# Routing outputs of two expert layers by scatter, and finding a token limit bit by bit

## The chip, the cores and the metric

One core of a Trainium2 chip runs the whole program in one launch. The metric is the device time of an execution in microseconds (us). The engines are TensorE (PE; PEld is its weight load), VectorE (DVE), ScalarE (ACT), GpSimd (POOL) and SyncE (SP), which only issues transfers and waits.

## The reference

The model is a decoder of four layers on 16 sequences of 64 tokens with 128 features, in float32. Each layer has self attention (or a substitute), cross attention and a feed-forward, twelve blocks in a row, each added to x. Two of the feed-forwards are mixtures of experts, and the change is in them.

Layer 1: the softmax of `flat @ Wgate` over 8 experts, the best 2 per token; an expert takes its first 256 tokens by position; its output, a GELU layer with biases b1 and b2, is multiplied by the gate and added to the token.

Layer 2, from the reference:

```python
_, topi = jax.lax.top_k(scores, K)                    # 16 experts, 2 per token
capacity = math.ceil(N * K / n_experts * 1.25)        # 160
def per_expert(gid, w1, w3, w2):
    ...
    wm = jnp.where(assigned, w_tok, -jnp.inf)         # this expert's tokens, with their logit
    vals, idx = jax.lax.top_k(wm, capacity)           # at most 160, the largest logits
    xs = flat[idx]
    y = _swiglu(xs, w1, w3, w2) * jnp.where(valid, vals, 0.0)[:, None]
    return (idx, y)
out = jnp.zeros_like(flat).at[idxs.reshape(-1)].add(ys.reshape(-1, Dx))
shared = jax.vmap(lambda w1, w3, w2: _swiglu(flat, w1, w3, w2))(sw1, sw3, sw2)
out = out + shared.mean(0)                            # two shared experts on all tokens
```

## The kernel before

The tokens lie in 8 tiles of 128 (token on partition, feature along the row). X holds the running sum; XN a normalized tile set; HT, QT, KT and CT feature-major copies; BIG, EXTRA and ROOM are work areas. The program is a row of phases. `phase(...)` opens a block in which each engine has its own instruction list; all engines meet at its end, and the next phase starts only then. Within a phase the order is that of each engine's list, and semaphores order the engines among each other.

An expert layer is `normalize`, `route`, `sparse_experts`. `route` computes the logits, the two best experts per token and, in layer 2 ("logit"), the limit: the masked logits are transposed to 16 rows of 1024 (line 811), copied twice, and twenty rounds of `max` and `match_replace` (lines 908 and 909) strike out the 160 largest of each row; the result is transposed back (line 837). Beside that search PE, ACT and POOL compute the two shared experts and experts 0 and 1 densely on all tokens (lines 822 to 866). `slots` then numbers the tokens within their experts and writes INDEX (a row in DRAM for each token and choice) and SHARE (the gate). In `sparse_experts` POOL scatters XN by INDEX to `xs` in DRAM (16 indirect transfers of 128 rows, line 988), SP reads the experts' slots back (line 1003), PE, ACT and DVE run the experts one after the other on slots, DVE copies an output (line 1097), SP stores it to `ys` (line 1007), and after the last store POOL gathers 16 times by INDEX (line 994) and DVE adds share times gathered row to X (line 1116). Layer 1 runs 8 experts of 256 slots, layer 2 the other 14 of 160. The bias b2 of layer 1 comes in by a matmul of a row of ones (line 1047).

The slot tables must be zero where no token lands. `zero_tables` (line 2165) lets POOL clear EXTRA and store it four times to DRAM in the first `normalize` of the program, beside the statistics. ACT issues the loads of most expert weights when `sparse_experts` starts (lines 1064, 1138 and 1164).

Of the kernel before, what the change touches and what calls it, by code (L numbers as in the profile page):

```python
# [18 lines left out]
F32 = mybir.dt.float32  # L19
BF16 = mybir.dt.bfloat16  # L20
# [11 lines left out]
MAGIC = 12582912.0  # L32
NEVER = -3.0e38
# [30 lines left out]
    ("token", 8), ("slot1", 8), ("slot2", 14),  # L64
]

# [14 lines left out]
def shape_constants():  # L81
# [32 lines left out]
    c["slot2"] = np.tile(np.arange(14) * 160 + 1, (P, 1))  # L114
# [26 lines left out]
def decoder_kernel(nc, d, out, first=0, last=12):  # L141
# [19 lines left out]
    with ctx:  # L161
# [5 lines left out]
        XN = sb("XN", [P, TILES, P])  # L167
# [16 lines left out]
        SHARE = sb("SHARE", [P, 2, TILES])  # L184
        INDEX = sb("INDEX", [P, 2 * TILES], mybir.dt.uint32)
# [22 lines left out]
        tables_zeroed = nc.alloc_semaphore("tables_zeroed")  # L208
        xs1_dram = nc.dram_tensor("xs1_dram", (4096, P), F32).ap()
        ys1_dram = nc.dram_tensor("ys1_dram", (4096, P), F32).ap()  # L210
        xs2_dram = nc.dram_tensor("xs2_dram", (4288, P), F32).ap()
        ys2_dram = nc.dram_tensor("ys2_dram", (4288, P), F32).ap()
# [534 lines left out]
        def route(srcT, wg, E, K, kind, capacity):  # L747
# [11 lines left out]
            RED = BIG[1][:, 2048:2048 + TILES]  # L759
            MASKB = BIG[1][:, 2304:2304 + n // 2].bitcast(BF16).rearrange("p (t e) -> p t e", t=TILES)  # L760
            WM = BIG[2][0:16, 0:TOK]
            WR = BIG[2][0:16, TOK:2 * TOK]
            KEPT = BIG[2][0:16, 2 * TOK:3 * TOK]
            W8 = BIG[2][0:16, 3 * TOK:3 * TOK + 8]
            TAKEN, LEAST = -3.2e38, NEVER
# [3 lines left out]
            rounds = capacity // 8  # L769
            CHUNKS = 2  # L770
            PAIRS = (E, 0)
            columns = 2 * CHUNKS * P

            SW = [[BIG[0][:, 2560 + i * columns:2560 + (i + 1) * columns] for i in range(3)],
                  [QT[:, 0:columns], QT[:, columns:2 * columns], KT[:, 0:columns]]]
            SHID = [BIG[3][:, c * TOK:(c + 1) * TOK] for c in range(2 * CHUNKS)]
            SGATE = [EXTRA[:, c * TOK:(c + 1) * TOK] for c in range(2 * CHUNKS)]
            STEPS = 4 * CHUNKS
            with phase("logits", "scored", "vec", "masked", "counted", "turned", "kept", "back",
                       "sloaded", "smade", "sacted", "sgated", "sout", "ssaved") as (block, s):  # L780
                if kind == "logit":
                    @block.sync
                    def _(sp):
                        for W, unit in zip(SW, PAIRS):
                            for dst, name in zip(W, ("L2f_w1", "L2f_w3", "L2f_w2")):
                                sp.dma_start(dst, d[name][:, unit * CHUNKS * P:unit * CHUNKS * P + columns])\
                                    .then_inc(s["sloaded"], 16)

                    @block.gpsimd
                    def _(pool):  # L790
                        for c in range(4 * CHUNKS):
                            hid, gate = SHID[c % (2 * CHUNKS)], SGATE[c % (2 * CHUNKS)]
                            pool.wait_ge(s["sacted"], 2 * c + 2)
                            pool.tensor_tensor(hid, hid, gate, ALU.mult).then_inc(s["sgated"], 1)

                @block.tensor
                def _(pe):
# [3 lines left out]
                    pe.wait_ge(s["masked"], 1)  # L801
                    if kind != "logit":

                        for t in range(TILES):
                            for b in range(t + 1):
                                mm = pe.matmul(before[:, t, :], (upperb if b == t else onesb)[:, :], MASKB[:, b, :],
                                               start=b == 0, stop=b == t)
                        mm.then_inc(s["counted"], 1)
                    else:
                        for t in range(TILES):  # L810
                            mm = pe.transpose(PS[0:16, 2 + t // 4, (t % 4) * P:(t % 4 + 1) * P], PROB[:, t, :], ident)
                        mm.then_inc(s["turned"], 1)
                        pe.wait_ge(s["sloaded"], 96)
                        for pair, W in enumerate(SW):
                            for n in range(STEPS):
                                c, h = n // 2, n % 2
                                if n >= 2:
                                    pe.wait_ge(s["sacted"], pair * STEPS + n - 1)
                                elif pair == 1:
                                    pe.wait_ge(s["ssaved"], 1)  # L820
                                for k in range(2):
                                    mm = pe.matmul(PS[:, 4 + 2 * h + k, :], W[k][:, c * P:(c + 1) * P],
                                                   srcT[:, h * HALF:(h + 1) * HALF], start=True, stop=True)
                                mm.then_inc(s["smade"], 1)
                            pe.wait_ge(s["sgated"], (pair + 1) * 2 * CHUNKS)

                            for first in (range(2) if pair == 1 else range(1)):
                                mine = range(first * CHUNKS, (first + 1) * CHUNKS) if pair == 1 else range(2 * CHUNKS)
                                for t in range(TILES):
                                    for c in mine:  # L830
                                        mm = pe.matmul(PS[:, 4 + 2 * first + t // 4, (t % 4) * P:(t % 4 + 1) * P],
                                                       SHID[c][:, t * P:(t + 1) * P], W[2][:, c * P:(c + 1) * P],
                                                       start=c == mine[0], stop=c == mine[-1])
                            mm.then_inc(s["sout"], 1)
                        pe.wait_ge(s["kept"], 1)
                        for t in range(TILES):
                            mm = pe.transpose(before[:, t, :], KEPT[:, t * P:(t + 1) * P], ident[0:16, 0:16])
                        mm.then_inc(s["back"], 1)
                        pe.wait_ge(s["masked"], 2)
                        order = PS[:, 2, 0:TILES * E].rearrange("p (t e) -> p t e", t=TILES)  # L840
                        for t in range(TILES):
                            for b in range(t + 1):
                                mm = pe.matmul(order[:, t, :], (upperb if b == t else onesb)[:, :], MASKB[:, b, :],
                                               start=b == 0, stop=b == t)
                        mm.then_inc(s["counted"], 1)
# [1457 lines left out]
```

## Time and profile before

| | us |
|---|---|
| median of 3 runs | 1660.84 (1656.63 to 1662.38) |
| profiled execution, its own time | 1660.78 |
| its span, first to last instruction | 1658.9 |
| mean granted TensorE clock | 0.813 of 2.4 GHz |

In the profile PE is busy for 1149.5 us (69% of the span), PEld 808.4, DVE 824.6, ACT 565.7, POOL 291.9. L12 is line 12 of the kernel above. A line of the timeline gives start, duration, engine, line, operation, output and input with their shapes, how many were merged, and in brackets how long the engine had been idle and what ended that.

### The profile page before, as it was taken

How to read it: one execution, taken by the hardware profiler on the slowest of the kernel's cores; microseconds unless marked ns; L12 is line 12 of the kernel's file. 1: busy time of each engine (PE TensorE's matmuls, PEld its weight loads, DVE VectorE, ACT ScalarE, POOL GpSimd, SP SyncE). 2: the span in 40 equal slices, each digit the busy share in tenths (PEclk: the TensorE clock that was granted, in tenths of full speed). 3: DMA queues.
4: the chain of work that ended last, by engine and by line, in shares of the span. 5: the costliest groups of instructions: out<-in, count | busy, mean ns of one | idle time of the engine just before them, and what ended most of it. 6: DMA issues, size and time to landing. Idle time of an engine off the chain costs nothing. (4 is left out here: it accounts for less than half of the span.)

```text
span 1658.9 us, 31626 instructions
## 1 busy us (share of the span) xinstructions
PE 1149.5 (69%) x13181; PEld 808.4 (49%) x13181; DVE 824.6 (50%) x1992; ACT 565.7 (34%) x967; POOL 291.9 (18%) x265
## 2 busy tenths in 40 slices
PE   2187699887977777583646776345888888886851
PEld 2065444354754444452434544342667666664531
DVE  1675433455544543454014679134555565663657
ACT  1153323234333222342212532114444444433441
POOL 1012000022020000011230122331333323320200
PEclk9687799968589998776776878575999999998875
DMA  7000176200000000002210010611000000000000
GB/s 285 1 1 15 47 192 192 83 1 1 1 2 2 2 2 2 1 1 79 84 42 0 2 39 0 193 46 65 2 2 2 2 2 2 2 2 1 2 1 13
DMA packets 30656, 58.63 MB, mean 35 GB/s; under 512 B 4329, under 2 KB 18409, under 8 KB 29746
## 3 DMA queue, kind: packets, MB, share of 16 engines
q1 hardware_dynamic: 20402, 34.56, 7.2%
q10 hardware_dynamic: 7488, 13.52, 2.2%
q0 software_dynamic: 2624, 8.52, 1.4%
q8 instruction: 105, 1.72, 0.4%
q14 instruction: 37, 0.30, 0.1%
HBM read 47.18 MB, written 9.40 MB: 34 GB/s over the span
## 5 line engine op out<-in xcount | busy, mean ns | idle before, releaser
L566 POOL TENSOR_TENSOR BIG<-KT,CS 128x512 f32<-128x512 f32 x64 | 64.5, 1039 | 541.8 <-SPq L157 476.1
L654 DVE TENSOR_REDUCE BIG<-PS 128x16 f32<-128x1024 f32 x64 | 78.4, 1225 | 100.0 <-PE PS L604 98.8
L700 ACT ACTIVATE BIG<-BIG 128x1024 f32<-128x1024 f32 x64 | 67.6, 1056 | 69.4 <-DVE BIG L655 68.8
L628 PE MATMUL PS<-VD,BIG 128*64 128x18 f32 x2048 | 83.2, 226 | 8.4 <-ACT BIG L694 7.9
L628 PEld LDWEIGHTS PS<-VD,BIG 128*64 128x64 f32 x2048 | 77.7, 157 | 20.8 <-issue 17.6
L615 PE MATMUL PS<-CS,BIG 128*128 128x128 f32 x512 | 85.5, 322 | 0.0
L694 ACT ACTIVATE BIG<-PS 128x512 f32<-128x512 f32 x128 | 71.5, 595 | 37.6 <-PE PS L615 36.5
L1336 DVE TENSOR_TENSOR BIG<-BIG 128x1024 f32<-128x1024 f32 x32 | 39.2, 1226 | 82.9 <-ACT BIG L1328 82.9
L655 DVE TENSOR_TENSOR BIG<-PS,BIG 128x1024 f32<-128x1024 f32 x64 | 78.4, 1225 | 2.2
L615 PEld LDWEIGHTS PS<-CS,BIG 128*128 128x128 f32 x512 | 72.9, 169 | 7.0 <-issue 3.8
L296 PE MATMUL PS<-CS,XN 128*128 128x128 f32 x80 | 22.7, 465 | 76.4 <-DVE XN L289 76.4
L604 PE MATMUL PS<-BIG,QT 32*64 32x256 f32 x1024 | 56.9, 503 | 24.5 <-POOL BIG L566 16.3
L1625 PE MATMUL PS<-BIG,HT 128*128 128x512 f32 x128 | 66.5, 656 | 3.5 <-ACT BIG L1753 3.5
L1308 PE MATMUL PS<-HT,BIG 128*128 128x512 f32 x128 | 60.1, 593 | 2.2 <-PEq L157 2.2
L1298 PE MATMUL PS<-BIG 128*128 128x512 f32 x128 | 60.4, 594 | 1.3 <-DVE BIG L1336 1.3
L1328 ACT ACTIVATE BIG<-PS 128x1024 f32<-128x1024 f32 x32 | 32.8, 1024 | 80.4 <-PE PS L1308 80.4
L1753 ACT ACTIVATE BIG<-PS 128x512 f32<-128x512 f32 x64 | 38.1, 597 | 52.4 <-PE PS L1625 52.4
L296 PEld LDWEIGHTS PS<-CS,XN 128*128 128x128 f32 x80 | 14.6, 182 | 83.7 <-DVE XN L289 78.6
L1414 PE MATMUL PS<-WT,BIG 128*16 128x128 f32 x504 | 27.1, 288 | 33.6 <-DVE BIG L1460 33.1
L988 POOL DMA_INDIRECT xs_dram<-XN,INDEX x32 | 31.1, 971 | 91.3 <-issue 91.3
L1641 PE MATMUL PS<-BIG,EXTRA 64*64 64x64 f32 x1280 | 47.0, 219 | 0.0
L1775 ACT ACTIVATE EXTRA<-PS 128x256 f32<-128x256 f32 x64 | 24.6, 384 | 65.7 <-PE PS L1641 63.0
(419 smaller groups left out, 2604.2 us busy)
## 6 DMA issues: line engine op xcount, KB each, us to landing
BIG<-gates_dram SPq DMA_DIRECT2D x64, 256.0 KB, 4.0
WT<-weights_dram ACTq DMA_DIRECT2D x1, 4685.5 KB
BIG<-L2f_w_dram ACTq DMA_DIRECT2D x36, 128.0 KB, 3.7
BIG<-L0f_w_dram SPq DMA_DIRECT2D x16, 256.0 KB, 3.3
BIG<-L1f_w_dram ACTq DMA_DIRECT2D x12, 256.0 KB, 8.0
ys_dram<-EXTRA POOLq DMA_DIRECT2D x2, 1024.0 KB, 17.6
BIG<-L3a_w_dram SPq DMA_DIRECT2D x1, 2048.0 KB, 8.1
xs_dram<-EXTRA POOLq DMA_DIRECT2D x1, 1152.0 KB, 14.8
```

The costliest lines, as they stand in the source:

```text
L566: pool.tensor_tensor(KM[t], KT[:, t * P:(t + 1) * P].unsqueeze(1).broadcast_to([P, GROUPS, P]), cst("gmask").unsqueeze(2).broadcast_to([P, ...
L604: mm = pe.matmul(PS[q, g, 0:256].rearrange("p (r k) -> p r k", r=4), QT[rows, t * P + b * SEQ:t * P + (b + 1) * SEQ], KM[t][rows, :, q], s ...
L615: mm = pe.transpose(PS[:, 4 + half, (j % 4) * P:(j % 4 + 1) * P], EX[t % 3][:, j * P:(j + 1) * P], ident)
L628: mm = pe.matmul(mixed[q, 2 * j:2 * j + 2, :], PT[t % 2][:, j, q], VD[:, PER * t + b, j, :, :], start=True, stop=True)
L654: c.step(dve.tensor_reduce(m, S, AX.X, ALU.max))
L655: dve.tensor_tensor(four(EX[t % 3]), S, m.unsqueeze(3).broadcast_to([P, 4, 4, SEQ]), ALU.subtract)\
L694: act.activation(PT[t % 2][:, 4 * half:4 * half + 4, :], PS[:, 4 + half, :].rearrange("p (j q) -> p j q", j=4), ACT.Copy)\
L700: act.activation(EX[t % 3], EX[t % 3], ACT.Exp).then_inc(s["exped"], 1)
L1298: pe.matmul(PS[:, 6 + h, :], W2[u][:, c * P:(c + 1) * P], HID[c % 2][:, h * HALF:(h + 1) * HALF], start=False, stop=False, skip_group_chec ...
L1308: mm = pe.matmul(PS[:, 2 * (c % 2) + h, :], W1[unit % 2][:, c * P:(c + 1) * P], HT[:, h * HALF:(h + 1) * HALF], start=True, stop=True)
L1625: pe.matmul(PS[:, 6 + t % 2, :], HT[:, t * P:(t + 1) * P], W4[:, bass.ts(h, HALF)], start=True, stop=True).then_inc(s["projected"], 1)
L1641: mm = pe.matmul(corner(bank, rows, t), blocks(left)[rows, t, :], blocks(right)[rows, t, :], start=True, stop=True)
```

## The change

- The limit of 160 is no longer struck out by maxima. The smallest logit that is kept is found as a bit pattern, two bits a round, for all 16 experts at once: DVE compares all logits with three candidates for each expert, PE adds the comparisons over all tokens with a matrix of ones (so that every partition has the count), and DVE picks the digit. Sixteen rounds and a first one for the sign. Ties are numbered in order of tokens.
- All sixteen experts of layer 2 run on slots; the dense products of experts 0 and 1 are gone. The two shared experts move into `sparse_experts`, as `dense`, while the tokens are scattered.
- A slot's row has 130 columns (ROW): the token's features, the number of the row in `ys` to which its output belongs, and its share. DVE multiplies an expert's output by the share and POOL scatters it to `ys`, which has one row for each token and choice. At the end SP and ACT read `ys` by plain transfers and DVE adds it to X in four halves.
- `slots` becomes `label` and moves from `route` to the start of `sparse_experts`; the first choice's scatters start before the second's numbers are made. `rename` rewrites a token's number and share between its two scatters.
- The weights are loaded by SP in `route` and, for layer 2's experts 7 to 15, at the start of `sparse_experts`. b2 is loaded to all partitions and added by DVE.
- `zero_tables` is gone; SP fills the tables from arrays in DRAM during the second block.

In `l0_attn` and in `l0_xattn`'s list of SP:

```diff
-            normalize(X, XN, HT, 1e-5, beside=zero_tables)
+            normalize(X, XN, HT, 1e-5)
...
                     sp.dma_start(REL[:, :, :, :], d["rel"]).then_inc(s["rel"], 16)
+                    for xs, ys, slots in ((xs1_dram, ys1_dram, d["slots1"]), (xs2_dram, ys2_dram, d["slots2"])):
+                        sp.dma_start(flat(xs[2 * TOK:, :]), flat(slots)).then_inc(tables_ready, 16)
+                        sp.dma_start(flat(ys[0:2 * TOK, :]), flat(d["nothing"])).then_inc(tables_ready, 16)
                     sp.wait_ge(s["rel"], 16)
```

In `route`, PE's list for layer 2:

```diff
+                        for i in range(2 + len(DIGITS)):
+                            pe.wait_ge(s["tried"], i + 1)
+                            if i <= len(DIGITS):
+                                m = E if i in (0, len(DIGITS)) else 3 * E
                                 for t in range(TILES):
+                                    mm = pe.matmul(PS[:, 2, 0:m], onesb[:, :], COUNTED[:, 0:m // E, t, :],
+                                                   start=t == 0, stop=t == TILES - 1)
+                            else:
+                                for t in range(TILES):
+                                    for b in range(t + 1):
+                                        pe.matmul(PS[:, 1, 2 * E * t:2 * E * (t + 1)], (upperb if b == t else onesb)[:, :],
+                                                  SPLIT[:, b, :, :], start=b == 0, stop=b == t)
...
+                            mm.then_inc(s["summed"], 1)
```

In `route`, DVE's list for layer 2:

```diff
-                        for r in range(rounds):
-                            c.step(dve.max(W8, WR))
-                            c.step(dve.match_replace(WR, W8, WR, TAKEN))
...
+                        for i, b in enumerate(DIGITS):
+                            m = 1 if b < 0 else 3
+                            c.step(dve.tensor_tensor(COUNTED[:, 0:m, :, :], PROB.unsqueeze(1).broadcast_to([P, m, TILES, E]),
+                                                     threes(CAND)[:, 0:m, :].unsqueeze(2).broadcast_to([P, m, TILES, E]),
+                                                     ALU.is_ge))
+                            dve.sem_inc(s["tried"], 1)
+                            if i + 1 < len(DIGITS):
+                                c.mark(dve.tensor_tensor(threes(NEXT).bitcast(UINT), threes(CAND).bitcast(UINT), bits(i + 1),
+                                                         ALU.bitwise_xor))
+                            dve.wait_ge(s["summed"], i + 2)
+                            if b >= 0:
+                                c.step(dve.tensor_scalar(SEL, total, float(capacity), float(2 ** b), ALU.is_ge, ALU.mult))
...
+                                    c.step(dve.tensor_reduce(DIGIT.bitcast(INT), SEL.rearrange("p (j e) -> p e j", j=3),
+                                                             AX.X, ALU.add))
+                                c.step(dve.tensor_tensor(threes(CAND).bitcast(UINT), threes(NEXT).bitcast(UINT),
+                                                         DIGIT.bitcast(UINT).unsqueeze(1).broadcast_to([P, 3, E]),
+                                                         ALU.bitwise_xor))
```

In `sparse_experts`, POOL's list, and the fetch that SP (k = 0) and ACT (k = 1) end with:

```diff
+                    pool.wait_ge(tables_ready, 64)
+                    pool.wait_ge(s["labelled"], 1)
                     for t in range(TILES):
+                        pool.indirect_dma_start(xs, place(INDEX[:, t:t + 1]), XNR[:, t, :], None).then_inc(s[first[t]], 16)
+                    pool.wait_ge(s["labelled"], 2)
+                    for t in range(TILES):
+                        pool.wait_ge(s["renamed"], 2 * t + 2)
+                        pool.indirect_dma_start(xs, place(INDEX[:, TILES + t:TILES + t + 1]), XNR[:, t, :], None)\
+                            .then_inc(s["second"], 16)
+                    for e in range(E):
+                        pool.wait_ge(s["kept"], 2 * e + 2)
+                        for b in range(2):
+                            pool.indirect_dma_start(ys, place(XS[e][0:rows, b, P:P + 1].bitcast(UINT)),
+                                                    YS[e % ring][0:rows, b, :], None).then_inc(s[back[e]], 16)
+
+                def fetch(eng, k):
+                    for e in range(E):
+                        eng.wait_ge(s[back[e]], 32)
+                    for h in range(2):
+                        at = k * TOK + h * HALF
+                        eng.dma_start(G[k][:, 4 * h:4 * h + 4, :], ys[at:at + HALF, :].rearrange("(t p) f -> p t f", p=P))\
+                           .then_inc(s[moved_in[2 * k + h]], 16)
```

In `sparse_experts`, DVE's list:

```diff
+                    label(dve, c, E, table, s["labelled"])
+                    def rename(t):
+                        dve.wait_ge(s[first[t]], 16)
+                        dve.tensor_scalar(XNR[:, t, P:P + 1].bitcast(UINT), cst("token")[:, t:t + 1], float(TOK), None,
+                                          ALU.add).then_inc(s["renamed"], 1)
+                        dve.tensor_copy(XNR[:, t, P + 1:P + 2], SHARE[:, t:t + 1]).then_inc(s["renamed"], 1)
...
                     def keep(e):
                         dve.wait_ge(s["ymade"], e + 1)
+                        if e >= ring:
+                            dve.wait_ge(s[back[e - ring]], 32)
...
+                        for b in range(2):
+                            dve.tensor_scalar(y[:, b, :], o[:, b, :], XS[e][0:rows, b, P + 1:P + 2], None, ALU.mult)\
+                               .then_inc(s["kept"], 1)
```

In `l2_ffn`, DVE's part of `dense`:

```diff
+            def shared_sums(dve, s, rename):
+                for i in range(8):
+                    c, h = i // 2, i % 2
+                    dve.wait_ge(s["dacted"], i + 1)
+                    a = SHID[c][:, h * HALF:(h + 1) * HALF]
+                    dve.tensor_tensor(a, a, PS[:, 3 + 2 * h, :], ALU.mult).then_inc(s["dgated"], 1)
+                    rename(i)
```

The shared experts' products wait on PE for the gate of two products earlier (`dgated`), their down products for all eight gates, and experts follow them in PE's list. A ring of four buffers holds outputs on their way to `ys`.

## Rows read from the trace of the kernel before

**Rows 1.** Table of stretches: busy us and count by engine, granted clock, DMA share, GB/s.

```profile
15.80:32.80 17.00, 0.00 (x0) 0.00 (x0) 0.00 (x0) 0.00 (x0) 0.00 (x0) 1.00 0.91 382
779.00:803.00 24.00, 0.11 (x1) 0.11 (x2) 0.00 (x0) 0.00 (x0) 15.61 (x16) 0.50 0.65 229
968.40:1037.80 69.40, 50.33 (x244) 32.63 (x244) 63.09 (x99) 18.39 (x33) 18.81 (x8) 0.87 0.00 0
```

**Rows 2.** Timeline around the end of the program's first normalize, POOL and ACT.

```profile
13.75 0.56 POOL L2170 DMA_DIRECT2D ys_dram<-EXTRA  x1
...
32.81 1.91 ACT L318 ACTIVATE BIG<-HT 128x2048 f32<-128x2048 f32 x1 [17.06 <-PEq L157]
```

**Rows 3.** DMA view of the first 40 us: a queue's packets, MB, share; an issue's landing.

```profile
q0 software_dynamic: 576, 4.33, 25.6%
...
ys_dram<-EXTRA POOLq DMA_DIRECT2D x2, 1024.0 KB, 17.6
```

**Rows 4.** Timeline of layer 1's experts, from the kept mask to the end.

```profile
773.41 0.23 DVE L945 SCALAR_TENSOR_TENSOR BIG<-PS,BIG 128x64 f32<-128x64 f32 x1
...
798.43 0.96 POOL L988 DMA_INDIRECT xs_dram<-XN,INDEX  x1 [0.30 <-issue]
800.68 3.97 SPq L1003 DMA_DIRECT2D EXTRA<-xs_dram  x8
...
847.15 0.42 DVE L1097 COPY EXTRA<-PS 128x256 f32<-128x256 f32 x1 [2.58 <-PE PS L1049]
...
871.37 0.35 DVE L1116 SCALAR_TENSOR_TENSOR X<-BIG,SHARE,X 128x128 f32<-128x128 f32 x1
```

**Rows 5.** Timeline of PE over one expert of layer 1.

```profile
819.41 1.89 PE L1030 MATMUL PS<-KT,BIG 128*128 128x256 f32 x8
...
821.45 0.48 PE L1047 MATMUL PS<-BIG,CS 1*128 1x128 f32 x2
...
821.86 1.16 PE L1049 MATMUL PS<-BIG 128*128 128x128 f32 x8
...
824.36 1.89 PE L1030 MATMUL PS<-KT,BIG 128*128 128x256 f32 x8
```

**Rows 6.** Timeline of DVE in layer 2's routing and experts.

```profile
967.97 0.29 DVE L900 TENSOR_TENSOR BIG<-BIG 128x128 f32<-128x128 f32 x1
...
1026.01 0.29 DVE L914 TENSOR_TENSOR BIG<-BIG,PS 128x128 f32<-128x128 f32 x1 [0.96 <-PE PS L837]
...
1027.79 0.25 DVE L956 TENSOR_SCALAR BIG<-CS 128x8 f32<-128x8 f32 x2 [1.03 <-PE PS L843]
...
1032.96 4.36 DVE L925 SCALAR_TENSOR_TENSOR X<-PS,GATE,X 128x128 f32<-128x128 f32 x16
...
1092.22 0.42 DVE L1097 COPY EXTRA<-PS 80x256 f32<-80x256 f32 x1 [0.46 <-PE PS L1049]
...
1094.33 0.42 DVE L1097 COPY EXTRA<-PS 80x256 f32<-80x256 f32 x1 [0.46 <-PE PS L1049]
...
1097.16 0.42 DVE L1097 COPY EXTRA<-PS 80x256 f32<-80x256 f32 x1 [0.46 <-PE PS L1049]
...
1121.16 0.35 DVE L1116 SCALAR_TENSOR_TENSOR X<-XR,SHARE,X 128x128 f32<-128x128 f32 x1
```

**Rows 7.** Groups by line and shape: count, busy us, mean ns, idle before them.

```profile
L662 DVE RECIPROCAL BIG<-PS 128x16 f32<-128x16 f32 x64 | 16.0, 251 | 29.1 <-PE PS L628 29.1
...
L822 PE MATMUL PS<-HT,QT 128*128 128x512 f32 x32 | 14.0, 595 | 1.1 <-ACT XR L865 1.1
...
L831 PE MATMUL PS<-BIG 128*128 128x128 f32 x64 | 9.0, 313 | 3.6 <-POOL BIG L794 3.6
...
L895 DVE TENSOR_TENSOR BIG<-BIG 128x512 f32<-128x512 f32 x1 | 0.7, 693 | 0.0
```

**Rows 8.** Landing times, us from issue: scatters of line 988, loads of line 1003.

```profile
DMA to landing us min/median/max: 2.2/4.1/6.5
...
EXTRA<-xs_dram SPq DMA_DIRECT2D x8, 128.0 KB, 2.4
```

More of the change, by code:

```diff
@@ L19 @@
 F32 = mybir.dt.float32
+UINT = mybir.dt.uint32
+INT = mybir.dt.int32
 BF16 = mybir.dt.bfloat16
@@ L768, in route @@
             before = PS[:, 1, 0:n].rearrange("p (t e) -> p t e", t=TILES)
[L769 to L781, printed above, removed]
+            COUNTED = BIG[2][:, 0:3 * n // 2].bitcast(BF16).rearrange("p (j t e) -> p j t e", j=3, t=TILES)
+            SPLIT = BIG[2][:, 1024:1024 + n].bitcast(BF16).rearrange("p (t k e) -> p t k e", t=TILES, k=2)
+            CAND, NEXT, SEL = (BIG[2][:, 2048 + 64 * i:2048 + 64 * i + 3 * E] for i in range(3))
+            DIGIT = BIG[2][:, 2304:2304 + E]
+            with phase("logits", "scored", "vec", "masked", "counted", "tried", "summed") as (block, s):
+                if prefetch is not None:
                     @block.sync
                     def _(sp):
[L784 to L794, printed above, removed]
+                        prefetch(sp)
                 @block.tensor
@@ L835, in _ @@
[L835 to L844, printed above, removed]
@@ L966, in slots @@
-            c.step(dve.tensor_copy(INDEX[:, :].rearrange("p (k t) -> p k t", k=2), MISS))
-            for k in range(2):
-                c.step(dve.tensor_tensor(HIT, V, wide(SLOT[:, k, :]), ALU.is_equal))
-                c.step(dve.tensor_tensor(HIT, HIT, gate, ALU.mult))
-                c.step(dve.tensor_reduce(SHARE[:, k, :], HIT, AX.X, ALU.add))
-        def sparse_experts(E, rows, chunks, gated, weights, weight_loads, xs, ys, XS, YS, XT, HID, G, gain, shift, bias,
-                           prelude, b2):
+            number(1, SHARE[:, :])
@@ L974, in sparse_experts @@
+        def sparse_experts(E, rows, chunks, gated, weights, loaded, table, xs, ys, XS, YS, XT, HID, G, gain, shift, bias, b2,
+                           early, dense=None):
             n = 2 * rows
-            loaded = [f"loaded{e}" for e in range(E)]
+            ring = len(YS)
             slots_in = [f"slots{e}" for e in range(E)]
-            mixed = [f"mixed{t}" for t in range(TILES)]
-            with phase("scattered", "stored", "turned", "moved", "made", "acted", "ready", "ymade", "kept", "summed",
-                       "b2", *loaded, *slots_in, *mixed) as (block, s):
+            back = [f"back{e}" for e in range(E)]
+            first = [f"first{t}" for t in range(TILES)]
+            moved_in = [f"moved_in{k}{h}" for k in range(2) for h in range(2)]
+            with phase("labelled", "vec", "renamed", "second", "turned", "moved", "made", "acted", "ready", "ymade", "kept",
+                       "summed", "dmade", "dacted", "dgated", "dout", "dadded",
+                       *slots_in, *back, *first, *moved_in) as (block, s):
@@ L1010, in _ @@
+                    fetch(sp, 0)
                 @block.tensor
                 def _(pe):
+                    if dense is not None:
+                        dense[0](pe, s)
                     def turn_slots(e):
@@ L1063, in _ @@
                 def _(act):
-                    weight_loads(act, s, range(2, E))
+                    if dense is not None:
+                        dense[1](act, s)
                     def move(e):
@@ L1157, in weights, with load @@
+            SHID = [ROOM[:, c * TOK:(c + 1) * TOK] for c in range(4)]
             def weights(e):
-                a = (e % 5) * 768
-                return [BIG[e // 5][:, a + i * 256:a + (i + 1) * 256] for i in range(3)]
-            def loads(eng, s, which):
+                b, at = homes[e]
+                return [BIG[b][:, at + i * 256:at + (i + 1) * 256] for i in range(3)]
+            def load(sp, which):
                 for e in which:
                     for name, buf in zip(names, weights(e)):
-                        eng.dma_start(buf, d[name][:, (e + 2) * 256:(e + 3) * 256]).then_inc(s[f"loaded{e}"], 16)
```

347 lines of the change are left out of this document (188 added, 159 removed).

## The prediction

> **What bounds the kernel now.** I read the page first: one core, every block of the decoder in a row, no engine busy for more than 69% of the span, so what an edit is worth has to be read from the stage that it touches. The table of stretches then shows where hardly anything but one chain runs [rows 1]. From 15.8 to 32.8 us no engine does anything while the DMA engines are 0.91 busy. From 968.4 to 1037.8 VectorE is busy for 63.09 of 69.4 us: the limit of 160 tokens for each expert is found there by twenty rounds of eight maxima. Between 779 and 803 only POOL works. The timeline shows such stretches around both blocks of experts: in the feed-forward of decoder layer 1 the last scatter of tokens starts at 798.43 and only then SP reads slots, and after the last output copy at 847.15 everything waits for stores and sixteen gathers until 871.72 [rows 4]; in that of layer 2 the same tail runs from 1097.16 to 1121.51 [rows 6]. I call the two L1 and L2, as the code does.
>
> **The start.** POOL's last zero fill is issued at 13.75 and lands a median of 17.6 us after its issue, so at about 31.4; ScalarE, idle since 15.75, goes on at 32.81 [rows 2, 3]. No instruction of normalize waits for the fills; the end of its phase does, by this reading, because POOL ends the phase with its own transfers outstanding. SP's and ACT's loads were outstanding across the end of the first phase and did not hold it. The change takes the fills off POOL. The next phase should start some 0.5 us after 15.75: -16.6 us. The other reading is that the loads themselves hold the phase; then only the fills' 4.33 MB go, at 382 GB/s, and it is -11.3 [rows 1, 3]. I take the first since the idle ends 1.4 us after POOL's landing.
>
> The new fills (four transfers, about 4.5 MB) go to SP's queue behind the load of REL in the second block. Their cover is long: the first scatter is 640 us later. SP waits there for REL alone, which was issued first; I take +0.5, between 0 and 3.5 us if the five transfers share the engines evenly.
>
> **L1, ahead of the experts.** Weights are now issued by SP in route (17 issues of about 0.5 us [rows 4], hidden under the 10 us that route takes) and no longer compete with the scatters. VectorE's numbering moves into the next phase, and POOL starts when the first eight indices stand, about ten small VectorE instructions (2.5 us by the 0.2 to 0.3 us that such ones take [rows 6]) after a phase start of about 774.3, 0.5 us behind the kept mask [rows 4]: 776.9. Sixteen scatters at 0.96 + 0.30 us [rows 4] give a last start at 795.9 against 798.43. The second eight each wait for the first's landing (2.2 to 6.5 us [rows 8]) and two small VectorE instructions; ten us lie between them, so this wait is covered. Rows are 520 bytes instead of 512; POOL's issue, not the transfers, sets the pace there. SP reads slots at 798.2 instead of 800.68: -2.5.
>
> **L1, the experts.** One expert takes 4.95 us on PE, and PE has no gap [rows 5]. The two pairs of bias matmuls, 0.41 us each from one start to the next, go; the bias is added by VectorE, which is nearly idle. Eight times 0.82: -6.6. That leaves 4.13 us a round; POOL, with two scatters per expert, needs 2.53.
>
> **L1, the tail.** Before: 847.15 to 871.72, 24.6 us. After: bias and two products by the share on VectorE (1.0), two scatters of POOL (0.1 + 1.26, and 2.25 from the start of the last to SP's answer, as 798.43 to 800.68 [rows 4]), then four fetches of 256 KB. These move 1 MB in 512-byte rows, as the eight slot loads did, which took 3.97 us of issue and 2.4 of landing [rows 4, 8], 5.5 us when two queues issue them, and three halves of X at 0.69 behind them [rows 7]: 7.7. Sum 12.3, so -12.3. L1 together: -21.4.
>
> **L2, the search.** It replaces everything between 968.3 and 1026.0 [rows 6]: the transposition, two copies, 20 rounds of MAX8 and MATCH_REPLACE and the way back, 57.7 us. New: a first count, 15 rounds with three candidates, one with one. A round is a comparison of 128x384 (0.56, between 0.29 for 128x128 and 0.69 for 128x512 [rows 6, 7]), eight bf16 matmuls with the semaphores both ways, and three small instructions that depend on each other, the first from PSUM (0.25 [rows 7], then 0.22 twice, plus 0.03 each). For PE's part no row has the shape: 36 such matmuls with 16 columns left VectorE idle for 1.03 us [rows 6]; eight with 48 columns lie between a third of that and all of it, 0.35 to 1.05; I take 0.75. That is 2.12 a round, 31.8 for 15, 34.5 with the two short rounds: the search ends at 1002.8. Splitting ties, 44 ordering matmuls and seven more VectorE instructions of 0.29 cost 5.0, to 1007.8; the numbering and the additions into X that ended at 1037.32 [rows 6] are no longer there. The two dense experts and the shared one that ran on PE, ACT and POOL were hidden under the old search; taking them away is worth nothing by itself, but the shared one now needs another cover.
>
> **L2, scatter beside the shared expert.** Phase start 1008.3, first index at 1011.2, last scatter start at 1030.3, slots in SBUF at 1034.5. PE meanwhile has eight pairs of 128x512 products (14.0 us at 2.4 GHz, 2.6 more since the granted clock falls to 0.50, 1.2 GHz, where PE does next to nothing, as between 779 and 803 us [rows 1], and so I expect it after the search), the last gate (1.3) and 9.0 us of down products [rows 7]: 27.1, to 1035.4. VectorE's wait for landed scatters sits between the gates, but scatters come every 1.26 us and gates every 1.75. So the shared expert is covered all but 0.9 us, and it is what ends last. ACT is free for it because 36 load issues left its queue; SP's 27 load issues (13 us) end before the scatters do. Expert 0 starts at 1035.4 instead of 1062.5, on a warm clock.
>
> **L2, the experts and the tail.** PE's round is 2.11 us [rows 6]. Each expert now has two scatters on POOL. No row has one with 80 indices; with 128 it takes 1.26 [rows 4]. If they scale with the indices, 0.9, PE stays the bound; if not, 2.53 a round, and the ring of four outputs makes VectorE and PE follow POOL. The bounds are 2.11 and 2.53; I take 2.53, the only row there is. First output scattered at 1041.3 (two rounds and the first turn), 31 scatters later 1080.7, landed 1082.9, fetched and added 1090.6. Against 1121.5: -30.9; with PE as the bound 1084.0, -37.5.
>
> **Sum.** -16.6 + 0.5 - 21.4 - 30.9 = -68.4, against the profiled execution's own 1660.78 us (span 1658.9); that is the median of the three runs, 1660.84, within 0.1. Forecast 1592 us. Differences under 0.3%, 5 us, I count as none.
>
> **The rivals.**
> The start gives only 11.3: 1598. Against it speaks the landing time above; for it, that all DMA traffic also ends then.
> The scatters of 80 rows are shorter and PE keeps the pace: 1586. Nothing in the trace decides it.
> The rounds of the search are dearer, every one a chain over VectorE and PE with small instructions: at 2.9 us each, with PE's wait at 1.05 and the odd access patterns at half as much again, 15 x 0.8 = 12 us, 1604.
> Slower than before: each scatter of expert outputs keeps POOL until it has landed, 1.26 + 2.25 = 3.5 us instead of 1.26. L2 would end at 1041.3 + 31 x 3.5 + 2.3 + 7.7 = 1159.8, 38.3 later than before, and L1 at 874.4, 2.7 later; with the start's 16.1 gained the time is 1686. It decides from 2.96 us per scatter, where 46 of them eat up the whole gain. Against it: 15 scatters of the old kernel followed each other at 1.26 while landing took up to 6.5 [rows 4, 8]. For it: in those stretches VectorE did nothing, and the new scatters run beside its gates and products.
> The Trainium skill speaks for this rival: SBUF — State Buffer, section "SBUF: two separate sides", says that a VectorE instruction in a two-port mode locks GpSimd out while it writes descriptors, so that a transfer of about 620 ns becomes about 3100. By that figure a scatter takes an estimated 3.7 us and the time would be about 1695. No run here shows it yet, and the products by the share are short and in L2 read PSUM, so I give it little.
> That the change does nothing: the idle start and the search are removed by construction, so only the scatters at 2.9 to 3.1 us could cancel them.
>
> **Chances.** Forecast 0.50; start at 11.3, 0.18; shorter scatters 0.12; dearer rounds 0.13; serial scatters 0.05; cancelled 0.02. The range reaches from the shorter scatters with a little more, 1578, to dearer rounds together with the smaller start and a late rel load, 1612; the last two cases and some 0.12 of the others stay out. Faster 0.93, same 0.02, slower 0.05.
>
> **What would show it.** Right: the second phase starts near 16.5; no MAX8 on 16x1024; the search about 34 us from the last masked score to the split; the first slots read within 1 us of the shared expert's last product; bias matmuls gone and 4.1 us per expert in L1; POOL without a gap through L2's experts; 12 us from the last expert's output to the end. Wrong: POOL's idle between scatters labelled with anything other than the output it waits for, VectorE waiting for a landed scatter between gates, or a search round over 2.6 us.

## The result, and the profile after

| | before | after |
|---|---|---|
| median of 4 runs, us | 1661.55 (1656.63 to 1662.38) | 1583.82 (1571.24 to 1587.7) |
| ratio | | 0.9525, interval 0.9469 to 0.9581 |
| profiled execution, its own time | 1660.78 | 1587.7 |
| its span; mean granted clock | 1658.9; 0.813 | 1585.8; 0.809 |

The kernel is 4.75% faster. Both kernels' times move by over 1% with TensorE's granted clock (after: 1587.7 us at 0.809, 1571.24 at 0.824; before, in a later run, 1637.13 at 0.83), so what follows compares stages of traces, not single times.

Profile against profile the span is 73.1 us shorter; the forecast's sum was 68.4. By stretches, each from the first instruction of one stage to that of the next:

| stretch | before | after | change | forecast |
|---|---|---|---|---|
| start to the second phase | 32.8 | 16.2 | -16.6 | -16.6 |
| layer 0's self attention | 85.2 | 87.0 | +1.8 | 0 |
| layer 0's cross attention, to POOL's first product behind REL | 16.0 | 16.8 | +0.8 | +0.5 |
| on to layer 1's kept mask | 639.4 | 639.3 | 0 | 0 |
| L1, to the next phase | 99.1 | 75.9 | -23.3 | -21.4 |
| layer 2's attention, to the masked logits | 95.7 | 97.6 | +1.9 | 0 |
| L2, to the next phase | 155.3 | 118.1 | -37.2 | -30.9 |
| the rest | 535.3 | 534.8 | -0.5 | 0 |

The start, on the timeline of ScalarE in the kernel after. Before, the second of these rows had 17.06 us of idle time ahead of it [rows 2]:

```profile
15.18 0.60 ACT L322 ACTIVATE HT<-PS 128x512 f32<-128x512 f32 x1 [0.43 <-PE PS L310]
16.22 1.91 ACT L332 ACTIVATE BIG<-HT 128x2048 f32<-128x2048 f32 x1 [0.44 <-PEq L166]
```

L1 in the kernel after, on the timeline, from the kept mask to the next phase:

```profile
759.37 0.21 DVE L932 SCALAR_TENSOR_TENSOR BIG<-PS,BIG 128x64 f32<-128x64 f32 x1
...
782.74 0.96 POOL L991 DMA_INDIRECT xs_dram<-XNR,INDEX  x1 [0.30 <-issue]
785.11 3.97 SPq L1015 DMA_DIRECT2D EXTRA<-xs_dram  x8
...
807.15 1.95 PE L1059 MATMUL PS<-BIG,ROOM 128*128 128x128 f32 x16
808.93 1.89 PE L1042 MATMUL PS<-KT,BIG 128*128 128x256 f32 x8
...
821.90 0.42 DVE L1132 TENSOR_TENSOR EXTRA<-PS,BIG 128x256 f32<-128x256 f32 x1 [0.84 <-PE PS L1059]
...
825.12 0.96 POOL L996 DMA_INDIRECT ys_dram<-EXTRA  x1 [0.30 <-issue]
827.44 0.91 SPq L1004 DMA_DIRECT2D HT<-ys_dram  x2
...
833.46 1.29 DVE L1156 TENSOR_TENSOR X<-X,ROOM 128x512 f32<-128x512 f32 x2
835.22 1.28 ACT L315 ACT_TABLE_LOAD   x1 [16.05 <-PEq L166]
```

From the mask to the first read of slots it is 25.7 us (27.3 before), from there to the last output 36.8 (46.5), from there to the next phase 13.3 (25.4) [rows 4]: -1.5, -9.7 and -12.1. The last output is ready 1.78 us after the one before it, so its scatters queue on POOL; 2.3 us pass until SP sees the last landed, 3.8 until the first quarter of `ys` is there.

L2 in the kernel after, on the timeline: one round of the search, its end, the scatters, the first and last outputs, the tail:

```profile
932.53 0.29 DVE L860 TENSOR_TENSOR BIG<-BIG 128x128 f32<-128x128 f32 x1
...
934.07 0.56 DVE L879 TENSOR_TENSOR BIG<-BIG 128x384 bf16<-128x384 f32 x1
934.74 0.37 PEld L808 LDWEIGHTS PS<-BIG,onesb 128*128 128x128 bf16 x8 [1.25 <-DVEq L882]
934.74 0.50 PE L808 MATMUL PS<-BIG,onesb 128*128 128x48 bf16 x8 [1.16 <-DVEq L882]
934.77 0.21 DVE L884 TENSOR_TENSOR BIG<-BIG,CS 128x48 uint32<-128x48 uint32 x1
935.28 0.21 DVE L888 TENSOR_SCALAR BIG<-PS 128x48 f32<-128x48 f32 x1 [0.30 <-PE PS L808]
935.52 0.21 DVE L890 TENSOR_REDUCE BIG<-BIG 128x16 int32<-128x48 f32 x1
935.76 0.21 DVE L892 TENSOR_TENSOR BIG<-BIG 128x48 uint32<-128x48 uint32 x1
936.01 0.56 DVE L879 TENSOR_TENSOR BIG<-BIG 128x384 bf16<-128x384 f32 x1
...
964.17 0.17 DVE L897 TENSOR_TENSOR BIG<-BIG 128x16 uint32<-128x16 uint32 x1
...
987.89 7.41 PE L1220 MATMUL PS<-KT,ROOM 128*128 128x128 f32 x64 [1.41 <-DVE ROOM L1236]
...
991.84 0.96 POOL L991 DMA_INDIRECT xs_dram<-XNR,INDEX  x1 [0.30 <-issue]
994.33 7.15 SPq L1015 DMA_DIRECT2D EXTRA<-xs_dram  x15
...
996.25 0.36 PE L1029 MATMUL PS<-CS,EXTRA 80*128 80x80 f32 x2 [0.95 <-DMA EXTRA<-xs_dram]
...
1002.19 0.92 POOL L996 DMA_INDIRECT ys_dram<-ROOM,EXTRA  x1 [9.39 <-DVE ROOM L1136]
1003.41 0.91 POOL L996 DMA_INDIRECT ys_dram<-ROOM,EXTRA  x1 [0.30 <-issue]
...
1039.66 0.91 POOL L996 DMA_INDIRECT ys_dram<-ROOM,BIG  x1 [0.31 <-issue]
1041.88 0.93 SPq L1004 DMA_DIRECT2D HT<-ys_dram  x2
...
1047.66 1.29 DVE L1156 TENSOR_TENSOR X<-X,XR 128x512 f32<-128x512 f32 x2
```

A round takes 936.01 - 934.07 = 1.94 us. Expert 0 (996.25) waits for its slots 0.95 us after the last shared product. From 1002.19 to 1039.66 POOL scatters 32 times at 1.21 us with only its issue gap of 0.30 between: it is busy or issuing all the time, and the experts follow it. Against the trace before [rows 6], where expert 0 starts at 1062.45, from the masked logits to expert 0 it is 63.4 us (94.2 before), from there to VectorE's last output at 1032.23 36.0 for 16 experts (34.7 for 14), and from there to the next phase 18.7 (26.4), of which POOL's queue of scatters takes the first 7.4.

The two stretches that grew without being touched, the one in layer 0's and the one in layer 2's self attention. The columns are the stretch, its length, busy time and count of PE, PEld, DVE, ACT and POOL, granted clock, DMA share, GB/s. Kernel before:

```profile
62.80:92.80 30.00, 12.33 (x155) 9.27 (x156) 12.06 (x13) 8.18 (x11) 10.33 (x9) 0.64 0.00 1
878.50:890.60 12.10, 5.78 (x20) 3.04 (x20) 2.57 (x3) 3.90 (x4) 0.00 (x0) 0.78 0.00 0
```

Kernel after:

```profile
46.20:76.20 30.00, 11.83 (x109) 8.78 (x110) 11.22 (x11) 6.91 (x8) 10.32 (x9) 0.50 0.00 1
841.20:855.00 13.80, 7.51 (x20) 4.67 (x20) 2.57 (x3) 3.87 (x4) 0.00 (x0) 0.62 0.00 1
```

In the second pair PE has the same 20 instructions, and they take 7.51 us instead of 5.78: the granted clock is 0.62 in place of 0.78, nearer 1.2 GHz. In the first it is 0.50 throughout in place of 0.64. The work of the stage is the same (552 matmuls in each trace), and where the clock rises in it differs between executions: layer 0's self attention took 87.0 us in this trace and 84.4 to 88.4 in the ten of the runs below, at a mean granted clock of 0.76 or 0.77 where it took under 85 and 0.72 to 0.74 where it took over 87.

### The profile page after: what moved, and what is told of

The parts are those of the page before. It is cut to its first block and busy times, and to the rows that moved or that the text cites. A ratio compares the mean times of both kernels' runs of the same rounds, so it can differ in the third digit from the quotient of the medians.

```text
span 1585.8 us, 31819 instructions
## 1 busy us (share of the span) xinstructions
PE 1126.9 (71%) x13217; PEld 794.2 (50%) x13217; DVE 803.2 (51%) x2069; ACT 553.1 (35%) x946; POOL 282.4 (18%) x268
## 3 DMA queue, kind: packets, MB, share of 16 engines
q0 software_dynamic: 2560, 4.49, 0.9%
## 5 line engine op out<-in xcount | busy, mean ns | idle before, releaser
L310 PE MATMUL PS<-CS,XNR 128*128 128x128 f32 x80 | 22.7, 465 | 64.3 <-DVE XNR L303 64.3
L310 PEld LDWEIGHTS PS<-CS,XNR 128*128 128x128 f32 x80 | 14.6, 183 | 71.4 <-DVE XNR L303 66.3
L1984 DVE TENSOR_TENSOR BIG<-BIG,PS 128x256 f32<-128x256 f32 x64 | 27.0, 421 | 40.0 <-PE PS L1724 38.5
```

## The experiments

**Who issues the fills.** The four fills back in the first `normalize`, once on SP's queue, once on POOL's (`beside=fill`); `aside` does in SP's list what `beside` does in POOL's:

```diff
...
         def l0_attn(counted):
-            normalize(X, XN, HT, 1e-5)
+            normalize(X, XN, HT, 1e-5, aside=fill)
...
                     sp.dma_start(REL[:, :, :, :], d["rel"]).then_inc(s["rel"], 16)
-                    flat = lambda a: a.rearrange("(p r) f -> p (r f)", p=P)
-                    for xs, ys, slots in ((xs1_dram, ys1_dram, d["slots1"]), (xs2_dram, ys2_dram, d["slots2"])):
-                        sp.dma_start(flat(xs[2 * TOK:, :]), flat(slots)).then_inc(tables_ready, 16)
-                        sp.dma_start(flat(ys[0:2 * TOK, :]), flat(d["nothing"])).then_inc(tables_ready, 16)
```

> The changed kernel with its four table fills (4.5 MB, from DRAM to DRAM) issued by SP in the first normalize again, where POOL issued fills in the kernel before; the second block's load of REL then stands alone on SP's queue. Theory of the forecast (POOL's own outstanding transfers held the end of that phase): SP's don't, so the second phase starts at 16.2 us as in the changed kernel, and the rel phase is 0.5 us shorter at most. Rival (all traffic must end before the phase does, whoever issued it): the fills' bytes are back in the way, 4.5 MB at 382 GB/s, the second phase starts about 11.7 us later, near 28. Second question: the changed kernel has lost 2.6 us of the 16.6 between the start and layer 1's experts; if the fills beside REL took them, they come back here; if TensorE's granted clock did, they don't.

> The same four fills in the first normalize, issued by POOL. Theory of the forecast: POOL's transfers hold the phase until they have landed, and the second phase starts some 15 us or more after 16.2 (32.8 in the kernel before, whose POOL issued its last fill at 13.75; here there is no memset ahead of them, so the issue is earlier and the landing may be too: 28 to 35). Rival (traffic, not the queue): the second phase starts where it starts with SP as the issuer, within 1 us.

ScalarE's timeline with the fills on SP:

```profile
15.78 1.91 ACT L337 ACTIVATE BIG<-HT 128x2048 f32<-128x2048 f32 x1 [0.44 <-PEq L166]
```

and with the fills on POOL:

```profile
34.26 1.91 ACT L332 ACTIVATE BIG<-HT 128x2048 f32<-128x2048 f32 x1 [18.49 <-PEq L166]
```

The same 4.49 MB, the same stage, and the next phase starts 18.5 us apart. With SP the DMA engines go on at 417 GB/s from 16 to 32 us while the next phase computes. So neither the loads nor the traffic held the phase; POOL's own transfers did, and the change owes its 16.6 us to taking them off that queue, not to moving them to the second block. Whether the chip or the code that ends a block waits for POOL's transfers, no run shows. In the second block they cost 0.7 to 0.8: from REL's issue to POOL's first product it is 4.84 us after, 4.14 with the fills first on SP, 4.00 before. The other 1.8 us of layer 0 lie ahead of the second block, so the fills can't have taken them. The times were 1564.57 us with SP at a granted clock of 0.827, 1600.54 with POOL at 0.817. Of the 17.5 us between them that the start does not explain, 15.9 lie in one later stretch with the same 3057 matmuls in both: 256.9 us at a granted clock of 0.91 with SP (from 384.6), 272.8 at 0.84 with POOL (from 404.9).

**Half of the output scatters.**

```diff
-                        for b in range(2):
+                        for b in range(1):
                             pool.indirect_dma_start(ys, place(XS[e][0:rows, b, P:P + 1].bitcast(UINT)),
                                                     YS[e % ring][0:rows, b, :], None).then_inc(s[back[e]], 16)
...
```

> The changed kernel without the scatter of the second half of every expert's output (those tokens' shares are left out of the sum), in both layers. If POOL's scatters set the pace of layer 2's experts, as the forecast took it (2.53 a round against 2.11 of PE; the trace of the changed kernel has 2.42), the experts fall to PE's 2.11 and the last scatter comes 15 x 0.31 + 1.2 = 5.9 us earlier; layer 1, where PE sets the pace and only the last two outputs queue on POOL, gains 1.2 to 2.5. Together -7 to -8 us. Rival (PE or the landing of outputs sets the pace): only the last scatter of each layer goes, -2.4 us.

POOL's timeline in the middle of layer 2's experts:

```profile
998.15 0.90 POOL L996 DMA_INDIRECT ys_dram<-ROOM,EXTRA  x1 [1.20 <-DVE ROOM L1136]
1000.26 0.91 POOL L996 DMA_INDIRECT ys_dram<-ROOM,EXTRA  x1 [1.21 <-DVE ROOM L1136]
```

POOL now waits for each output, and a round is PE's 2.11 us. From the first to the last output scatter layer 2 takes 30.5 us instead of 37.5 (37.5 to 37.6 in the three traces of the kernel after), layer 1 23.9 instead of 25.9: -7.0 and -2.0, of which 1.2 and 1.3 are the last scatter itself, which this kernel leaves out. POOL's issue sets the pace of layer 2's experts, at 2.42 a round, where the forecast took 2.53. The whole took 1573.13 us at 0.816.

**The bias by matmul again.**

```diff
+                            if b2 is not None:
+                                pe.matmul(o, cst("ones")[0:1, 0:rows], b2[0:1, e * P:(e + 1) * P], start=True, stop=False)
                             for c in range(chunks):
                                 mm = pe.matmul(o, hid(e, c)[:, b * rows:(b + 1) * rows], W[:, c * P:(c + 1) * P],
-                                               start=c == 0, stop=c == chunks - 1)
+                                               start=c == 0 and b2 is None, stop=c == chunks - 1)
...
```

> The changed kernel with layer 1's bias b2 put back on PE (a matmul of a row of ones ahead of each half's four products), and VectorE's addition gone. Forecast's term: 0.82 us per expert, so a round of 3.73 + 0.82 = 4.55. By the difference of the two traces (4.95 before, 3.73 after) the pair costs 1.22 and the round is 4.95 again; then the last output comes 8 x 1.22 = 9.8 us later. Behind it 1.5 to 2 us come back in either case, because the last two outputs no longer queue on POOL and VectorE's addition (0.42) is gone from the tail: layer 1 longer by 5 us (forecast's term) or by 8 (traces).

VectorE's products by the share, one pair for each expert, have the distance of a round:

```profile
778.67 0.61 DVE L1136 TENSOR_SCALAR EXTRA<-PS,EXTRA 128x128 f32<-128x128 f32 x2 [4.34 <-PE PS L1061]
783.62 0.61 DVE L1136 TENSOR_SCALAR EXTRA<-PS,EXTRA 128x128 f32<-128x128 f32 x2 [4.34 <-PE PS L1061]
```

4.95 us, as before the change. From the first to the last output scatter layer 1 takes 33.8 instead of 25.9, +7.9, the size that the traces gave and not the forecast's (1572.56 us at 0.832). The forecast read 0.41 us for a pair off the starts; the bias matmuls cost half as much again, because without them the sixteen products run as one block: 1.78 us from their first start to the next expert (807.15 to 808.93 after), where the two blocks with their pairs took 2.91 [rows 5], 1.13 of the 1.22 us. What in the two blocks makes them dearer was not tried.

**One bit a round.**

```diff
-DIGITS = list(range(29, 0, -2)) + [-1]
+TRIED = 1
+DIGITS = list(range(30, 0, -1)) + [-1]
...
```

> The changed kernel with the limit found one bit a round: 30 rounds with one candidate and the last one, instead of 15 with three. If a round is the chain that the rows of the changed kernel show (comparison 0.56, PE's turn 0.65 from its end to VectorE's next, three small instructions at 0.24), a round with one candidate is its last round's kind: comparison 0.29, turn 0.54, three at 0.20, 1.43 us; the search is 30 x 1.43 against 15 x 1.94, 13.9 us longer. Rival one: rounds have a fixed price, whatever their width (1.94): 29 us longer. Rival two: VectorE's columns set it, and a third of the candidates costs a third: 30 x 0.65, 9.6 us shorter.

VectorE's timeline, one round:

```profile
965.42 0.18 DVE L889 TENSOR_SCALAR BIG<-PS 128x16 f32<-128x16 f32 x1 [0.21 <-PE PS L809]
965.63 0.17 DVE L891 TENSOR_REDUCE BIG<-BIG 128x16 int32<-128x16 f32 x1
965.84 0.17 DVE L893 TENSOR_TENSOR BIG<-BIG 128x16 uint32<-128x16 uint32 x1
966.05 0.29 DVE L880 TENSOR_TENSOR BIG<-BIG 128x128 bf16<-128x128 f32 x1
966.49 0.18 DVE L885 TENSOR_TENSOR BIG<-BIG,CS 128x16 uint32<-128x16 uint32 x1
966.87 0.18 DVE L889 TENSOR_SCALAR BIG<-PS 128x16 f32<-128x16 f32 x1 [0.21 <-PE PS L809]
```

1.45 us a round, and 45.9 us instead of 31.5 from the masked logits to the limit: +14.4 (1592.72 us at 0.819). The rounds are the chain that the rows add up to; a round that tries a third of the candidates saves only a quarter.

**Without the shared experts.**

```diff
...
-                           (shared_products, shared_curves, shared_sums))
+                           (lambda pe, s: None, lambda act, s: None, renames))
```

> The changed kernel without layer 2's two shared experts (their part of the sum is left out), so that PE does nothing while tokens are scattered. Forecast's reading (their chain ends last, by 0.9 us): expert 0 starts 0.9 us earlier. Reading of the changed kernel's trace (expert 0 waits for its slots, 0.95 us after the last shared product): expert 0 starts at the same distance from the first scatter. In both readings PE comes to the experts from an idle 25 us; if that lowers its granted clock to 1.2 GHz as in layer 1's scatters, the first two experts take twice 2.1 us and the first output is scattered 2 to 4 us later, so that the work left out makes layer 2 longer; if POOL's pace then absorbs it, nothing is left of it at the end of the layer but that start.

Two stretches of its table, with PE's granted clock third from the end:

```profile
967.50:990.00 22.50, 0.00 (x0) 0.00 (x0) 5.89 (x38) 0.00 (x0) 14.41 (x16) 0.50 0.67 199
...
998.00:1002.00 4.00, 3.61 (x17) 3.33 (x16) 0.97 (x2) 1.04 (x3) 0.00 (x0) 0.50 0.65 146
```

Expert 0 starts 4.6 us after the last scatter of tokens, 4.4 with the shared experts: they are covered, and it is the slots that end last. But PE comes to the experts at 1.2 GHz, and the first output is scattered 14.1 us after the last scatter of tokens, where it was 10.4, 11.9 and 10.4 in the three traces of the kernel after. Nothing takes that back, since POOL's pace is fixed behind it: from that scatter of tokens to the next phase it is 63.0 instead of 59.1, 61.0 and 59.4. The other runs here that keep the shared experts and two scatters of 80 rows for each expert lie between 59.2 and 61.8. Work left out made this part of the layer 1.2 to 3.9 us longer, in one trace (1589.68 us at 0.803).

The shared experts do not always keep the clock up. In the second trace of the kernel after, expert 0 starts at 991.3 and the granted clock falls behind it, with the shared products done just before:

```profile
991.00:995.00 4.00, 2.94 (x15) 2.50 (x16) 0.49 (x1) 1.05 (x3) 0.00 (x0) 0.75 0.76 171
995.00:999.00 4.00, 4.00 (x30) 4.00 (x30) 1.22 (x4) 1.23 (x4) 0.40 (x1) 0.83 0.61 144
```

From expert 0's start to the first output it takes 5.9 us in six traces with the shared experts, 7.3 to 7.6 in three where the clock falls there, and 9.5 without them. The kernel before was in the last case: PE was busy for 0.05 us from 1037.8 to 1062.5, and the next 7.5 us, its first slotted experts, were granted 0.50.

**Longer rows in the tail**, with the fills first on SP, beside the kernel after on the same chip:

```diff
-    c["token"] = np.arange(TILES)[None, :] * P + p[:, None]
+    c["token"] = p[:, None] * TILES + np.arange(TILES)[None, :]
...
-                        eng.dma_start(G[k][:, 4 * h:4 * h + 4, :], ys[at:at + HALF, :].rearrange("(t p) f -> p t f", p=P))\
+                        mine = ys[k * TOK:(k + 1) * TOK, :].rearrange("(p t) f -> p t f", t=TILES)
+                        eng.dma_start(G[k][:, 4 * h:4 * h + 4, :], mine[:, 4 * h:4 * h + 4, :])\
...
-                        sp.dma_start(XS[e][0:rows, :, :], xs[at:at + n, :].rearrange("(b r) f -> r b f", b=2))\
+                        sp.dma_start(XS[e][0:rows, :, :], xs[at:at + n, :].rearrange("(r b) f -> r b f", b=2))\
```

> The changed kernel itself, beside the next one on the same chip: 4 to 6% under the kernel before. Its two tails are the measure for the next: from the last output scatter's start to the end of the last addition 9.3 us in layer 2.

> Three edits in one: the fills are issued by SP in the first normalize; a token's row in the table of outputs is 8 times its partition plus its tile, so that SP and ACT read 2 KB in a row for each partition where they read four rows of 512 bytes; and a slot's two rows lie together, 1040 bytes instead of twice 520. Fills: the rel phase is 0.7 us shorter (4.14 instead of 4.84 from REL's issue to POOL's first instruction). Rows: if the count of rows sets the 5.5 us in which 1 MB is read in each tail (190 GB/s), as the 382 GB/s of the start's larger rows suggests, each tail is 1.5 to 2.5 us shorter; together -4 to -6 us. Rival: issue, landing latency and the additions set the tail, and only the fills' 0.7 us remain.

The kernel after took 1585.29 us (median of 6; ratio to before 0.9581, 0.9506 to 0.9657), this one 1583.17 (0.9595, 0.953 to 0.966): not to be told apart. In the traces the rel phase is 0.8 us shorter, as expected, but from the last output scatter to the end of the additions L2's tail takes 9.0 us against 9.5, L1's 9.5 against 9.6. The rival holds: rows of 2 KB bring 0.1 to 0.5 us a tail, not 1.5 to 2.5 (9.0 in both tails of the next run, which has them too, against 9.4 in both beside it). Both issue, wait 3.6 to 3.8 us for the first 256 KB, and add. The Trainium skill (DMA: Bandwidth & Descriptors, section "Specifications") puts the smallest transfer at full rate at 512 bytes, which these tails bear out to within those 0.1 to 0.5 us.

**Three scatters for two experts.**

```diff
+                paired = rows < P
+                size = (96, 64) if paired else (P, P)
...
+                def part(e, b):
+                    if paired and b == 1:
+                        return e - e % 2, slice(64 * (e % 2), 64 * (e % 2) + 64)
+                    return e, slice(0, size[b])
...
-                        for b in range(2):
-                            pool.indirect_dma_start(ys, place(XS[e][0:rows, b, P:P + 1].bitcast(UINT)),
-                                                    YS[e % ring][0:rows, b, :], None).then_inc(s[back[e]], 16)
+                        for b in range(1 if paired and e % 2 == 0 else 2):
+                            o, m = (e, size[0]) if b == 0 else (part(e, 1)[0], P)
+                            pool.indirect_dma_start(ys, place(XS[o][0:m, b, P:P + 1].bitcast(UINT)),
+                                                    YS[o % ring][0:m, b, :], None).then_inc(s[back[e]], 16)
```

> Layer 2's 160 slots of an expert are cut into 96 and 64 instead of twice 80, and the 64 of two experts lie in one tile, on partitions 0 to 63 and 64 to 127, so that POOL scatters three times for two experts instead of four. The fills of SP in the first normalize and the order of rows by partition are taken along. By POOL's price (0.3 + 0.9 to 0.96 us a scatter) two experts need 1.22 + 1.22 + 1.26 = 3.7 us of POOL, 1.85 each, and PE's 2.11 sets the pace: the first to the last output scatter of layer 2 takes 15 x 2.11 + 1.2 to 2 = 33 to 34 us instead of 37.5, less 0.5 for 32 slot loads of SP in place of 16. With the fills (0.7) 4 to 5 us under the changed kernel. Rival: products with 64 rows on the upper partitions, or the outputs' wait for a pair, cost PE more than 0.3 us an expert, and the layer stays within 1 us of 37.5.

> The changed kernel beside the run above on one chip: 4 to 6% under the kernel before, 37.5 us from the first to the last output scatter of layer 2.

The ratios to the kernel before, 0.9535 (0.9454 to 0.9616) here and 0.9503 (0.9443 to 0.9562) for the kernel after, are not to be told apart. The traces are: it is 41.0 us from the first output scatter to the last instead of 37.6, where 33 to 34 were expected and the rival allowed 1 us around 37.5. PE's timeline:

```profile
1000.33 1.26 PE L1082 MATMUL PS<-BIG,ROOM 128*96 128x128 f32 x8
1001.52 1.35 PE L1065 MATMUL PS<-KT,BIG 128*128 128x160 f32 x8
1002.71 0.45 PE L1052 MATMUL PS<-CS,EXTRA 96*128 96x96 f32 x2
1003.09 1.26 PE L1082 MATMUL PS<-BIG,ROOM 128*96 128x128 f32 x8
```

POOL waits for outputs now, but a round of PE has grown from 2.11 to 2.76 us, at a granted clock of 1.00 in both. What POOL gave, PE took, and more. The eight down products take 1.26 instead of 1.04, the two transposes 0.45 instead of 0.30; why shapes of 96 and 64 rows leave such gaps was not tried.

## Why the prediction was right, and where its sizes were off

The forecast of 1592 us lies 8 us, 0.5%, above the median and 4.3 above the profiled execution, inside its range. Its mechanisms hold one by one.

- **The start**: -16.6, exactly, and by the reading it chose; the other reading (-11.3) is refuted by the two runs of the fills. The price of the moved fills was 0.8 for 0.5.
- **L1's experts** is the term most off: -9.7 for -6.6. The step that failed is "the two pairs of bias matmuls, 0.41 us each from one start to the next": removing them was worth 1.22 us an expert, since the products around them also close up. The difference of starts within one block does not price what breaks the block.
- **L1's head and tail**: -1.5 for -2.5 (POOL's first scatter came at 763.26, 0.9 us behind its index) and -12.1 for -12.3.
- **The search**: 31.5 us for 34.5. PE's turn, the term between bounds, cost 0.65 from the end of the comparison to VectorE's next, where 0.75 was taken; the three small instructions took 0.21 instead of 0.22 to 0.25, and a round 1.94 for 2.12.
- **L2's cover**: the shared expert was taken to end last by 0.9 us; the slots did, 0.95 us after it. Both chains are that close together, so it cost nothing. One sign that the prediction named for being wrong did appear: VectorE waited for landed scatters between gates, 1.75 us ahead of 976.40 and 1.28 ahead of 978.49. It cost PE nothing there, which was busy for all 5.00 us from 974 to 979.
- **L2's experts**: POOL binds, as chosen, at 1.21 a scatter for 1.26: -1.9 over 31. Eighty rows instead of 128 save 0.05 us, so the rival that scales with indices was wrong by its premise.
- **L2's tail**: 9.3 us for 9.9.
- **The slow rival**: a scatter starts 1.21 us after the one before, while landing takes 2.1 to 4.0, so POOL is not kept until it lands. VectorE worked during 26 of the 32 of layer 2, on products by the share during 19; the last six, with VectorE idle, took the same 0.90 to 0.91 us. The Trainium skill's figure of about 3100 ns (SBUF — State Buffer, section "SBUF: two separate sides") shows nowhere. The longest scatter of this trace took 1.31 us, the first of L1, and one of 1.20 stood in the same place before the change, with VectorE idle. Whether VectorE was in the mode that the page names can't be seen here.
- **Not in the sum**: +1.8 and +1.9 us where TensorE's granted clock rose later in stretches that the change does not touch. They hid a part of what the terms gave beyond the forecast: -76.8 without them, 8.4 more than the sum, 6.3 of it in L2. That the profiled total lies within 4.7 us of the sum is in part luck.

## What to carry to other kernels

Idle time at the end of a stage with traffic in flight is first a question of whose queue the traffic is on: move it to a queue whose transfers nobody must see end, before thinking about bytes. A stage that lost its old bound gets a new one at once: here POOL's fixed price per scatter, which hardly depends on rows; count its instructions, and price any re-tiling on the engine that would follow. And work beside a wait can be worth keeping even where it is not the bound: in six of nine traces TensorE came from it to the experts at 2.4 GHz and stayed there, and without it the first two rounds ran at 1.2 GHz.

## What the runs showed of the hardware that was not expected

- POOL's four plain transfers, issued by 12.4 us, held the end of a phase to 34.3; the same four from SP did not hold it at all (15.8).
- An indirect scatter costs POOL 0.90 us with 80 rows and 0.96 with 128, plus 0.30 between two.
- Leaving out 24.4 us of PE's work ahead of the experts left the granted clock at 0.50 for their first 7 us and cost 1.2 to 3.9 us, the range over eight traces that keep it.
- A pair of matmuls with one row among products of 128 rows cost 0.6 us (4.95 a round with two pairs, 3.73 with none), though from its start to the next start it is 0.41.
